# One fixed item per node tile in a graph kernel, edges counted by comparing keys, and self rows mixed on VectorE

## The diff under test

Every tile now has exactly one fixed item at its own number, which starts anew; items beyond the first 392 hold only the edges of tiles with more than 128. For the 48 octets that are fixed, the running maximum, the decay and the addition of the carried row are left out, and tiles are loaded at addresses known ahead. In both hops VectorE multiplies the own row in. In l2b VectorE does three of the eight last scalings of an octet. In ma the counts of the first 384 items are made by comparing each edge's key (node and relation) with the keys of its item; the old way remains for the items behind them, and matmuls on zeros stand between the message products. The tables are longer (896 items for 640).

```diff
+MAIN = TILES + 1
+MAX_ITEMS = MAIN + 2 * (N_EDGES // (P + 1))
 ITEM_CHUNKS = -(-(MAX_ITEMS + 3 * RING) // P)
...
-    COUNTED = TILES // RING
-    SCANNED = COUNTED + 8
-    LOOKED = SCANNED + COUNTED
+    FAST = OCTETS_FIXED * OCT
+    FAST_GROUPS = FAST // RING
+    FAST_CHUNKS = FAST // P
+    COUNTED = -(-MAX_ITEMS // RING) * RING + 3 * RING - FAST
...
+                def compare(g, odd):
+
+                    if not odd:
+                        dve.wait_ge(key_in[g % 2], (g // 2 + 1) * 16)
+                    for k in range(odd * HALF, (odd + 1) * HALF):
+                        j = g * RING + k
+                        if j >= 2:
+                            dve.wait_ge(s["compared"], j - 1)
+                        dve.tensor_scalar(same[:, j % 2, :], key_row[:, g % 2, k, :], key[:, j:j + 1], 0.0, ALU.is_equal, ALU.add,
+                                          accum_out=graph.share[:, j:j + 1]).then_inc(s["compared"], 1)
...
-                    if pair < COUNTED:
-                        count(pair)
-                    elif SCANNED <= pair < LOOKED:
-                        look_up(pair - SCANNED, (pair - SCANNED) % 2)
+                    if SCANS_AT <= pair < PAIRS_ALL - 8:
+                        keep_busy(pe, c, ps_spare, 3)
                     if pair + 2 < PAIRS_ALL:
                         turn(pair + 2)
-                    if pair == COUNTED - 1:
-                        with pe.Fori(COUNTED, groups) as g:
-                            count(g)
-                    if pair == SCANNED - 1:
+                    if SCANS_AT <= pair < PAIRS_ALL - 8:
+                        keep_busy(pe, c, ps_spare, 3)
+                    if pair == SCANS_AT - 1:
                         pe.wait_ge(s["summed"], 1)
-                with pe.Fori(COUNTED // 2, (groups + 1) // 2) as both:
-                    for h in range(2):
-                        look_up(both * 2 + h, h)
+                        with pe.Fori(FAST_GROUPS // 2, (groups + 1) // 2) as both:
+                            for h in range(2):
+                                look_up(both * 2 + h, h)
...
+                def load_tiles(octet, target, source, columns, loads):
+
+                    if octet.general:
+                        rows = rows_of("load", LOAD, octet)
+                        for q in range(OCT):
+                            sp.dma_start(target[:, q, :], source[bass.ds(rows[q], P), columns]).then_inc(loads[1][octet.half], 16)
+                    else:
+                        tiles = source[bass.ds(octet.item * P, OCT * P), :].rearrange("(k p) d -> p k d", p=P)
+                        sp.dma_start(target, tiles[:, :, columns]).then_inc(loads[0][octet.half], 16)
...
-                def diagonals(octet):
...
-                    pool.tensor_tensor(diag[:, 0:own_pe, :], c.ident[:].unsqueeze(1).broadcast_to([P, own_pe, P]),
-                                       guarded[:, octet.half, 0:own_pe].unsqueeze(2).broadcast_to([P, own_pe, P]), ALU.mult)\
-                        .then_inc(s["diag"], 1)
...
                 def guard(o):
                     pass_wait(dve, s, s["chance"], o.item + OCT)
-                    o.wait(dve, s["empty"])
-                    dve.tensor_tensor(guarded[:, o.half, :], share[:, o.both], empty[:, o.half, :], ALU.add).then_inc(s["guarded"], 1)
-
-                def wait_reuse(o):
-                    if not last_hop and o.after(1):
-                        pass_wait(dve, s, s["out_ready"], o.item - (OCT - 1))
+                    if o.general:
+                        o.wait(dve, s["empty"])
+                        dve.tensor_tensor(guarded[:, o.half, :], share[:, o.both], empty[:, o.half, :], ALU.add)\
+                            .then_inc(s["guarded"], 1)
+                    else:
+                        dve.scalar_tensor_tensor(guarded[:, o.half, :], peak[:, o.both], FLOOR, share[:, o.both], ALU.is_le, ALU.add)\
+                            .then_inc(s["guarded"], 1)
 
                 def add_self(o, h):
-                    at = slots_of(dve, dve_regs)
                     first, end = halves[h]
-                    if first <= own_pe:
+                    if h == 0:
                         pass_wait(dve, s, s["guarded"], o.number + 1)
-                        pass_wait(dve, s, in_x[o.half], (o.lap + 1) * 16)
-                    if h == 0:
-                        wait_reuse(o)
-                    for j, k in o.each()[max(first, own_pe):end]:
+                        pass_wait(dve, s, *o.landed(in_x))
+                        if not last_hop and o.after(1):
+                            pass_wait(dve, s, s["out_ready"], o.item - (OCT - 1))
+                    for j, k in o.each()[first:end]:
                         q = k % OCT
                         dve.wait_ge(s["agg_done"], o.item + bank_end(q))
-                        dve.scalar_tensor_tensor(like_sums(q, z[:, k, :]),
-                                                 like_sums(q, x[:, bass.ds(at[q] + o.base, 1), :].rearrange("p k d -> p (k d)")),
+                        dve.scalar_tensor_tensor(like_sums(q, z[:, k, :]), like_sums(q, x[:, k, :]),
                                                  guarded[:, o.half, q:q + 1], sums(q), ALU.mult, ALU.add).then_inc(s["mixed"], 1)
...
                 def add_up(o, h):
+                    if not o.general:
+                        return
...
                 def maximum(o):
                     o.wait(dve, s["e_done"])
-                    dve.tensor_reduce(peak[:], ps_e[:], AX.X, ALU.max).then_inc(s["peak"], 1)
+                    dve.tensor_reduce(peak[:, o.both], ps_e[:], AX.X, ALU.max).then_inc(s["peak"], 1)
+                    if not o.general:
+                        o.wait(dve, s["peak"])
+                        dve.tensor_scalar(below[:, o.half, :], peak[:, o.both], -1.0, -FLOOR, ALU.mult, ALU.min)\
+                            .then_inc(s["below"], 1)
+                        return
...
+                def scale_some(o):
+                    o.wait(dve, norm.shifted)
+                    for j, k in o.each()[:SCALED_BY_DVE]:
+                        dve.tensor_scalar(result[:, k, :], result[:, k, :], inv2.root[:, k:k + 1], norm.bias[:, k:k + 1], ALU.mult, ALU.add)\
+                            .then_inc(s["scaled"], 1)
...
+                    steps = [(add_residual, 0), (centre, 0), (scores, 2), (guard, 1), (part(add_self, 0), 1), (part(add_up, 0), 1),
+                             (have_variance, 0), (maximum, 2), (part(add_self, 1), 1), (part(add_up, 1), 1), (find_nodes, 3),
+                             (have_square, 1), (lambda o: inv2.square(dve, o), 0), (lambda o: inv2.weigh(dve, o), 0),
+                             (lambda o: inv2.improve(dve, o), 0), (square, 1), (weigh, 1), (shift_bias, 0), (improve, 1), (scale_some, 0)]
...
                 def apply(o):
                     pass_wait(act, s, norm.shifted, o.number + 1)
-                    for j, k in o.each():
+                    for j, k in o.each()[SCALED_BY_DVE:]:
                         act.activation(result[:, k, :], result[:, k, :], ACT.Identity, scale=inv2.root[:, k:k + 1],
                                        bias=norm.bias[:, k:k + 1]).then_inc(s["out_ready"], 1)
...
-                def own_rows(o, n):
-                    at = slots_of(pe, own_regs)
-                    if n == 0:
-                        o.wait(pe, s["diag"])
-                        pe.wait_ge(in_x[o.half], (o.lap + 1) * 16)
-                        pe.sem_inc(s["passed"], 1)
-                    for j, k in o.each()[2 * n:min(2 * n + 2, own_pe)]:
-                        q = k % OCT
-                        wait_sums(o, q)
-                        for out, cols in parts_of(q):
-                            pe.matmul(out, diag[:, q, :], x[:, bass.ds(at[q] + o.base, 1), cols].rearrange("p k d -> p (k d)"),
-                                      start=opens(q), stop=False)
+                        pe.wait_ge(s["mixed"], o.item + (bank_end(q) - OCT))
...
-                    steps = [(find_slots, 3), (find_own, 1), (part(own_rows, 0), 1), (part(aggregate, 0), 1), (part(own_rows, 1), 1)]
-                    steps += [(part(own_rows, 2), 1), (part(aggregate, 1), 1), (part(aggregate, 2), 1), (part(own_rows, 3), 1)] if not own_dve else [
-                              (part(aggregate, 1), 1), (part(aggregate, 2), 1)]
-                    steps += [(spread, 2), (part(aggregate, 3), 1), (part(fill, 16), 2), (part(turn_chances, 0), 2), (look_up, 3),
-                             (part(fill, 4), 2), (part(turn_chances, 1), 2), (part(fill, 4), 2)]
+                    steps = [(part(aggregate, 0), 1), (part(aggregate, 1), 1), (part(aggregate, 2), 1), (spread, 2), (part(aggregate, 3), 1),
+                             (part(fill, 16), 2), (part(turn_chances, 0), 2), (look_up, 3), (part(fill, 4), 2),
```

More of the change, by code:

```diff
@@ L45 @@
 HOPS_FIXED = -(-TILES // HOP) - 1
-assert EMPTY > NO_NODE
+OCTETS_FIXED = HOPS_FIXED * 2
```

(131 more changed lines are left out.)

277 lines of the change are left out of this document (121 added, 156 removed).

## The program it belongs to

```python
src, dst = edge_index                       # 25000 edges, drawn at random
# layer 1, run twice: mean over the edges of each relation r into a node
s = segment_sum(x[src] * (edge_type == r), dst); cnt = segment_sum(edge_type == r, dst)
out = x @ root + bias + sum_r block_diag(W[r]) @ (s / max(cnt, 1))
# layer 2: two hops, each
e = sum((concat(x[head], x[tail]) @ fc_w.T + fc_b) * rel[edge_type]); e = where(e > 0, e, 0.2 * e)
m = segment_max(e, head); w = exp(e - m[head]) / segment_sum(exp(e - m[head]), head)
x = segment_sum(x[tail] * w, head) + x
x = x / max(norm(x), 1e-12)
# behind the second hop: x = layernorm(residual + x)
```

## The kernel as it stood

| what | value |
|---|---|
| time, median of 3 runs | 6657.72 us (6646.8 to 6664.31) |
| span of the profiled execution, first to last instruction | 6924.1 us |
| mean granted TensorE clock | 0.935 |
| TensorE matmul busy | 6036.3 us (87%) |
| VectorE busy | 5018.1 us (72%) |
| ScalarE busy | 4517.3 us (65%) |
| GpSimd busy | 3702.0 us (53%) |
| memory traffic | 195 GB/s over the span |

### Its profile

One profiled execution on the slowest core, in us unless ns is written; L12 is line 12 of the kernel. 1 busy time (PEld: TensorE's weight loads), 2 busy tenths in 40 slices (PEclk: granted clock), 3 DMA queues, 4 the chain that ended last, 5 costly groups with the idle time before them and its releaser, 6 DMA issues. The chain is left out here.

```text
span 6924.1 us, 154954 instructions
## 1 busy us (share of the span) xinstructions
PE 6036.3 (87%) x34664; PEld 5008.9 (72%) x34665; DVE 5018.1 (72%) x17037; ACT 4517.3 (65%) x15396; POOL 3702.0 (53%) x3473
## 2 busy tenths in 40 slices
PE   6437999977899987899999788887888887999999
PEld 2226999966877775699999666665776766888888
DVE  9786999976555551277777677775666666898898
ACT  1866999952144441178888566665777776777777
POOL 0766777756366666544444444444554455444444
PEclk9658999988899998999999899998989998999999
DMA  1025777765566665577777566665666665444444
GB/s 39 2 6 162 211 210 211 211 187 163 164 184 189 192 182 166 163 215 220 218 221 219 167 203 201 198 200 158 206 198 194 196 203 175 117 127 125 126 126 119
DMA packets 1158773, 1173.00 MB, mean 169 GB/s; under 512 B 301535, under 2 KB 1032838, under 8 KB 1157701
## 3 DMA queue, kind: packets, MB, share of 16 engines
q1 hardware_dynamic: 1007108, 953.00, 45.3%
q0 software_dynamic: 151360, 216.47, 12.4%
HBM read 961.43 MB, written 392.14 MB: 195 GB/s over the span
## 5 line engine op out<-in xcount | busy, mean ns | idle before, releaser
L214 POOL DMA_INDIRECT landing_first<-messages,by_dst_meta x768 | 842.7, 1097 | 721.8 <-PE l1b_ps_b L1541 366.5
L214 POOL DMA_INDIRECT landing_last<-x,by_dst_meta x384 | 434.4, 1131 | 561.0 <-PE l_ps_a L1678 487.9
L1989 POOL DMA_INDIRECT landing_last<-z,by_src_meta x408 | 424.3, 1040 | 521.3 <-PE l2b_ps_g L2288 366.6
L1989 POOL DMA_INDIRECT landing_last<-x,by_src_meta x408 | 422.7, 1036 | 462.4 <-PE l2a_ps_g L2288 255.9
L214 POOL DMA_INDIRECT landing_first<-in_x,by_src_meta x384 | 407.7, 1062 | 196.7 <-PE l_ps_a L993 74.4
L1495 ACT ACTIVATE l1a_x_t<-l1a_ps_x,by_dst_first 128x256 f32<-128x256 f32 x400 | 168.0, 471 | 418.0 <-PE l1a_ps_x L1527 280.0
L1539 PE MATMUL l1b_ps_b<-root,l1b_x_t 128*128 128x256 f32 x1600 | 426.9, 389 | 1.4
L1539 PE MATMUL l1a_ps_b<-root,l1a_x_t 128*128 128x256 f32 x1584 | 418.1, 386 | 9.7 <-issue 6.1
L1003 PE MATMUL l_ps_b<-l_w,l_both 128*128 128x256 f32 x1624 | 419.3, 381 | 0.0
L1006 PE MATMUL l_ps_b<-l_w,l_agg_t 128*128 128x256 f32 x1624 | 418.0, 380 | 0.0
L1697 PE MATMUL l_ps_b<-l_w,l_mix_t 128*128 128x256 f32 x1592 | 396.6, 392 | 10.2 <-issue 7.7
(11 more groups left out here) (399 smaller groups left out, 19392.5 us busy)
## 6 DMA issues: line engine op xcount, KB each, us to landing
l_both<-in_x_both SPq DMA_DIRECT2D x416, 256.0 KB
l2a_x<-x SPq DMA_DIRECT2D x53, 1216.0 KB
z<-l2a_result SPq DMA_DIRECT2D x400, 152.0 KB
x<-l1b_result SPq DMA_DIRECT2D x392, 152.0 KB
l2b_x<-z SPq DMA_DIRECT2D x53, 1024.0 KB
l1b_x<-h SPq DMA_DIRECT2D x408, 128.0 KB
l1b_res<-x SPq DMA_DIRECT2D x408, 128.0 KB
l2b_res<-x SPq DMA_DIRECT2D x51, 1024.0 KB
```

Source lines behind the costliest of these rows:

```text
L214: pool.indirect_dma_start(gathered[:, slot, 0:D], None, source[0:count, :], bass.IndirectOffsetOnAxis(ap=rows, axis=0), bounds_check=limit ...
L1989: pool.indirect_dma_start(gathered[:, k, :], None, x_in[0:N_NODES, :], bass.IndirectOffsetOnAxis(ap=rows, axis=0), bounds_check=limit, oob ...
```

## Timing with the edit

Faster: a run takes 3.5% less time than it did.

The changed kernel takes 6424.69 us (median of 4 runs, 6419.27 to 6427.0) against 6653.1 us; the ratio is 0.9653, 95% interval 0.9639 to 0.9666. That is 228 us less.

The account below looks back on a forecast made before the run. No full engine bounds it; in each hop engines wait for one another once per octet. Terms -150, -90, -50 and +10 us sum to -280, scaled to -270: near 6390, stated as 6400 us, 6290 to 6530 in 8 of 10 cases.

Parts of the forecast that it names:

- 150, 90 and 50 us: Savings claimed in the trace for the second hop (3 us an octet, 50 octets), the first hop and the counting.
- GpSimd holds VectorE up: Second hop: VectorE seems held up while GpSimd's diagonals run, one small operation taking 1039 ns for 172, 0.9 us an octet.
- TensorE's own-row matmuls on the path: Second hop: TensorE loses 16 own-row matmuls an octet, 4.4 us, standing ahead of the scores that VectorE's maximum waits for.
- the risk that the forecast named, a lower clock: Hops: without own-row matmuls TensorE's clock falls, remaining matmuls stretch by over 4.4 us an octet; near 6720 us, slower 0.04.
- Three scalings from ScalarE to VectorE: Second hop: ScalarE sheds three scalings, 1.5 us an octet by its pace; VectorE takes them for about 1 us.
- First hop: VectorE loses eight additions, 4.3 us an octet, and the decay chain; 1.8 us an octet counted, -90 us.
- The forecast's next step, that the matmuls on zeros then limit: First hop: zero matmuls keep TensorE at 6.2 us of filling an octet, which then limits the gain.
- Counting stage: Messages with the count: comparisons go to VectorE beside the copies, most of 73 us returns, less about 20: -50 us.
- the 73 us between the stages with and without the count: Message stages, first to last copy: 397.7 us with the count, 324.7 us without; most of the difference should return.
- 20 for a longer start and the scan: Counting stage: a longer start and the scan of the remaining items cost about 20 us.
- Longer tables: Whole kernel: longer tables add about 10 us.
- The scale: Whole kernel: the trace's sum of -280 us times 6657.72/6924.1 gives -270 us of timed run.

## Looking back

### Why the prediction was right in its sum and wrong in several of its steps

The forecast was 6400 us, 253 us less than the 6653.1; the kernel took 6424.7 us, 228 us less. Three stages carry it. The stage that makes the messages and counts the edges gives 92 us: the new stage alone, put into the old kernel, took it to 6561.2 us. Against the trace of that kernel, which isn't stretched as the old kernel's own one is (6924.1 us profiled, 6653.1 timed), the second hop gives 88 us and the first hop 54 us between their first and last octet, the eight items that a hop takes at a time; some 22 us go back between the stages, and the other stages are shorter by 1 to 6 us each. The forecast had 150, 90 and 50 us for the second hop, the first hop and the counting. Its sum came near because the two hops were taken 98 us too large and the counting 42 us too small, and that is in part luck.

**What set the second hop.** In the old hop TensorE brought a node's own row into the sum with a diagonal matrix that GpSimd built, and both stood in a loop that is as long as an octet: GpSimd's eight gathers of the rows that the edges name, its diagonals, TensorE's own rows and sums, and then the next gathers, which wait for those sums. One turn of it goes from 4912.1 to 4930.6 us, 18.5 us. TensorE waited for the diagonals in 22 of 37 octets, and VectorE's maximum waited 49.5/37 = 1.3 us an octet for TensorE. The change takes both out of the loop; now TensorE waits for VectorE's scores, and an octet takes 17.1 us for 18.8. This is read from the traces: no kernel ran that takes the diagonals or the own rows alone out of the old hop.

**GpSimd holds VectorE up: right in kind, wrong in size.** The forecast put it at 0.9 us an octet, from an eight-element operation that took 1039 ns beside the diagonals and 172 ns without. With the diagonals built again in the new hop, and read by nobody, the kernel took 6546.0 us, 121 us more; that operation and four others of VectorE's inverse root then take 2.34 us more an octet. In the old hop, in the unstretched trace, that operation took only 195 ns: the diagonals met others there, the residual rows above all, which took 626 ns for 480, eight times an octet. With the small operations that is 1.3 us an octet, some 66 us over the hop; how much of it the octet felt is open, as TensorE was late there too. The Trainium skill says in "SBUF — State Buffer", section "Who interferes with whom", that VectorE and GpSimd share a pair of ports under an exclusive lock, that only some VectorE instructions use the pair, among them those with two inputs in SBUF beside a GpSimd instruction that reads SBUF, and that the one that issues second is blocked for the other's whole instruction. The trace agrees that VectorE is blocked to the end: its 0.17 us operation lasts 2.51 us and ends with GpSimd's 1.91 us one. Which of the two was issued first it doesn't show; VectorE's is recorded from 0.55 us earlier on.

**TensorE's own-row matmuls on the path: right for the old hop, too large, and without the next limit.** The forecast counted up to 4.4 us an octet for them, because they stood ahead of the score matmuls. They did, but in the old hop TensorE took up the scores only 1.7 us after VectorE had finished them. Without the own rows the wait turns round: TensorE idles 2.9 us an octet for the scores, the hop's granted clock is 0.90 (0.96 in the old hop), and behind the gap eight score matmuls take 1.91 us for 1.05, the lower of the two clock levels. With the same number of matmuls put back on zeros the gap is filled, the clock is 0.99, and the new kernel took 6395.1 us, 30 us faster. So the risk that the forecast named, a lower clock, did come, and filling the gap gives some 30 us back.

**Three scalings from ScalarE to VectorE: wrong.** The forecast gave ScalarE's 1.5 us an octet as a gain and VectorE's 1 us as a small price. In the new hop VectorE's is the side on the loop: scalings, residual rows, scores, then TensorE, the maximum, ScalarE's exponentials and squares, the inverse root. With all eight scalings on ScalarE the kernel took 6405.7 us, 19 us faster.

How the second hop's 88 us divide isn't isolated. The three changes undone in the new kernel give 121 us for the diagonals, less 30 for the own rows, less 19 for the scalings, but the diagonals cost 2.34 us an octet there and meet other operations in the old hop, so these are no shares of the 88. The shorter chain behind the maximum is a further candidate.

**First hop: right in kind, too large.** The forecast took 1.8 us an octet; 53.9/50.9 = 1.06 us came. VectorE did lose 4.3 us of additions, and most of it became idle time: its wait for ScalarE's squares in front of the inverse root went from 17.6/29 = 0.6 us an octet to 157.1/31 = 5.1 us. The forecast's next step, that the matmuls on zeros then limit, isn't borne out: with ten for twenty of them the kernel took 6478.5 us, 54 us slower, since TensorE waited for the scores instead, 2.9 us an octet for 1.0, at a clock of 0.91 for 1.00. Whether they would hold the octet at a full clock stays open, as the run changed both.

**Counting stage: right in kind, too small.** The forecast took 50 us: the 73 us between the stages with and without the count, less 20 for a longer start and the scan. Neither figure held. The new stage's copies span 268.7 us, no longer than the 274.3 us of the stage without a count, so the 20 us don't show there, and the old stage cost 92 us more than the new one. What is left is the pace of GpSimd's gathers: 199 of them between 1445 and 1715 us are busy for 203.6 us, with 0.30 us between two, 264 of the 270 us. That they set the pace is read from the trace; no run made them faster. Leaving out the matmuls on zeros there changed nothing (6423.4 us, at a clock of 0.90 for 0.96), so the gain doesn't hang on them; whether the 0.82 of the old stage cost it anything wasn't run. The likely gain is that products, one-hot making and copies of the count no longer take turns with the messages: in the old stage, in the stretched trace, TensorE waited 36.7 us for VectorE's one-hots between 1490 and 1690 us. No run takes these apart.

**Longer tables.** The forecast took 10 us. Some 22 us went back, 6 ahead of the counting stage, 5 between the hops and 11 behind the second; no run shows how much of this the longer tables are.

**The scale.** The forecast shrank its sum by the ratio of timed to profiled time, as if the old trace were stretched evenly. It was not: the messages without a count were stretched by 50 us, and the old second hop had an octet of 18.8 us where the rows said 21. The operation of 1039 ns was a reading of that trace too. The own rows weren't much changed by it (156.6/37 = 4.2 us an octet for 4.4), so the scale isn't what made their term too large.

### What to carry to other kernels

Before counting an engine's shed work as time, look at how late its next instruction is against what it needs from the other engines: of the time of that work the rest becomes a wait, and on TensorE the wait can cost clock. A GpSimd operation that nobody waits for can still set the time by holding VectorE up; look for small VectorE operations whose mean is far above that of the same operation elsewhere. If the profiled execution is longer than the timed ones, compare a stage that the change leaves alone before taking any stage's length as a term.

### What the runs showed of the hardware that I had not expected

- More work on TensorE made the second hop faster: 16 matmuls on zeros an octet took the granted clock from 0.90 to 0.99 and 30 us off the kernel. The Trainium skill says in "TensorE: Matmul & The Clock Gate", section "Part 1: The HAM clock gate (the "warmup" mystery)", that the clock follows how busy the array has been; the runs agree, in both hops (in the first, ten matmuls on zeros for twenty took it from 1.00 to 0.91).
- Behind a gap of 2.94 us in the second hop, and one of 2.55 us in the first hop with ten matmuls on zeros, in octets of some 17 us, eight score matmuls took 1.91 us for 1.05.
- A GpSimd operation of 1.91 us cost 2.34 us an octet, more than its own length. In each octet one VectorE operation was held, from 0.2 to 0.7 us before the start that the profile gives for GpSimd's; why it is held longer than GpSimd's recorded time stays open.
